# A two-layer decoder on eight cores: another fixed order of service for two groups and the weight preparation

**Profiler page.** One profiled execution on the slowest core, in us unless ns is written; L12 is line 12 of the kernel. 1 busy time (PEld: TensorE's weight loads), 2 busy tenths in 40 slices (PEclk: granted clock), 3 DMA queues, 4 the chain that ended last, 5 costly groups with the idle time before them and its releaser, 6 DMA issues.

```text
span 223.3 us, 5333 instructions; the slowest of 8 cores (216.8 to 223.3 us)
## 1 busy us (share of the span) xinstructions
PE 196.8 (88%) x2101; PEld 153.5 (69%) x2118; DVE 134.5 (60%) x373; ACT 94.6 (42%) x248; POOL 81.7 (37%) x110
## 2 busy tenths in 40 slices
PE   7988569789998999999998999977999979998870
PEld 2457334468786998999997896844587646887650
DVE  0367655922449768455854863477467565777963
ACT  2077233375433564555453446201537205635330
POOL 9409677333212755766445251010001010105161
PEclk9999999975799999999999999999999999999998
DMA  5916367450000140000021000141100210000000
GB/s 97 285 39 222 105 207 155 185 189 8 0 3 0 50 143 19 0 0 4 0 81 64 0 4 1 47 164 37 42 4 29 74 48 3 3 3 1 0 26 23
DMA packets 10249, 13.21 MB, mean 59 GB/s; under 512 B 1584, under 2 KB 7664, under 8 KB 10224
## 3 DMA queue, kind: packets, MB, share of 16 engines
q1 hardware_dynamic: 10224, 12.87, 18.9%
HBM read 7.78 MB, written 0.26 MB: 36 GB/s over the span
## 4 chain that ended last, share of the span: by engine, by line
PE 59%; DVE 20%; issue 4%; SPq 4%; ACT 4%; DMA 4%; POOL 3%; DVEq 0%; POOLq 0%; ACTq 0%
PE pair L729 8%; PE pair L575 7%; PE pair L750 7%; DVE row_max L1043 5%; PE pair L586 5%; PE pair L425 5%; PE pair L589 4%; PE pair L426 4%; PE pair L427 4%; PE pair L538 4%; DMA q_stack<-parts 4%; DVE x L971 2%; DVE work L1138 2%; PE pair L571 2%; PE pair L533 2%
## 5 line engine op out<-in xcount | busy, mean ns | idle before, releaser
L917 POOL TENSOR_TENSOR work<-work 128x256 f32<-128x256 f32 (+1 forms) x56 | 41.2, 736 | 46.8 <-DVE work L1138 39.7
L425 PE MATMUL pair<-xT_hi,w_lo 128*128 128x256 f32 (+1 forms) x116 | 37.7, 325 | 1.9 <-DVE work L1138 1.7
L832 ACT ACTIVATE work<-pair 128x256 f32<-128x256 f32 (+1 forms) x58 | 22.2, 383 | 38.4 <-PE pair L427 37.9
L1043 DVE TENSOR_REDUCE row_max<-pair 128x8 f32<-128x1024 f32 x24 | 28.4, 1219 | 11.7 <-PE pair L538 11.6
L1138 DVE SCALAR_TENSOR_TENSOR work<-work,pair 128x256 f32<-128x256 f32 (+1 forms) x58 | 23.6, 415 | 18.9 <-ACT work L833 18.6
L875 POOL TENSOR_TENSOR rstd<-var,half 128x2 f32<-128x2 f32 x12 | 8.3, 693 | 68.3 <-DVE var L966 68.3
L426 PE MATMUL pair<-xT_hi,w_hi 128*128 128x256 f32 (+1 forms) x116 | 32.6, 281 | 0.0
L427 PE MATMUL pair<-xT_lo,w_hi 128*128 128x256 f32 (+1 forms) x116 | 32.5, 280 | 0.0
L750 PE MATMUL pair<-busy 128*128 128x512 bf16 x103 | 30.4, 414 | 2.0 <-POOL half L869 1.3
L811 ACT ACTIVATE work<-pair 128x1024 f32<-128x1024 f32 (+1 forms) x30 | 24.9, 853 | 16.8 <-PE pair L575 16.5
L729 PE MATMUL pair<-plain,work 128*128 128x128 f32 (+1 forms) x192 | 28.5, 275 | 0.0
(11 more groups left out here) (138 smaller groups left out, 279.5 us busy)
## 6 DMA issues: line engine op xcount, KB each, us to landing
raw<-in_split SPq DMA_DIRECT2D x8, 352.0 KB, 4.7
k_stack<-parts SPq DMA_DIRECT2D x18, 128.0 KB, 2.3
q_stack<-parts SPq DMA_DIRECT2D x18, 128.0 KB, 2.1
plain<-in_plain SPq DMA_DIRECT2D x3, 384.0 KB, 4.3
plain<-in_plain SPq DMA_DIRECT2D x2, 320.0 KB, 4.6
raw<-in_split SPq DMA_DIRECT2D x2, 320.0 KB, 4.9
plain<-in_plain SPq DMA_DIRECT2D x2, 256.0 KB, 2.9
plain<-in_plain SPq DMA_DIRECT2D x1, 392.0 KB, 3.5
```

Of the source, the lines that this page charges most:

```text
L425: mm(out, wl, hi, start=True, stop=False)
L917: po.tensor_tensor(g.hidden_of(s, u)[0:n, :], g.gate[0:n, i, :], g.up[0:n, i, :], ALU.mult).then_inc(s.hid.sem, 1)
L1043: nc.vector.tensor_reduce(g.row_max[:, b, 2 * NG * hf:2 * NG * (hf + 1)], g.pair[hf][:].rearrange("p j (g k) -> p (j g) k", g=NG), AX, ALU ...
```

**Timings so far.**

- Time, median of 3 runs: 227.31 us (227.01 to 227.52)
- Span of the profiled execution, slowest core: 223.3 us (cores: 216.8 to 223.3)
- TensorE matmul, busy: 196.8 us, 88%
- TensorE weight load, busy: 153.5 us, 69%
- VectorE, busy: 134.5 us, 60%
- ScalarE, busy: 94.6 us, 42%
- GpSimd, busy: 81.7 us, 37%
- Chain that ended last: PE 59%, DVE 20%, issue 4%, SPq 4%, ACT 4%, DMA 4%, POOL 3%

**Reference program.**

```python
# layer 0
x = ln(x + linear_attention(x, Wqkv, bqkv, Wln, bln))           # no softmax, 128x128 state
x = ln(x + softmax_attention(x, ctx, Wq, Wk, Wv, Wo, biases))   # 16 heads of 8
x = ln(x + moe0(x))     # shared expert + top 1 of 7, all SwiGLU of width 352
# layer 1
x = ln(x + windowed_attention(x))                               # 16 heads, window of 64
x = ln(x + softmax_attention(x, ctx, Wq, Wk, Wv, Wo))
x = ln(x + moe1(x))     # shared expert of 128 + top 2 of 8 of width 64

def swiglu(h, w1, w2, w3):
    return (silu(h @ w1.T) * (h @ w3.T)) @ w2.T
```

**Modification.** Only the five strings of turns change. No instruction, tile, wait or transfer is added to or taken from the two groups or the weight program. Each string has the same number of turns of each program as before, except that TensorE's has 97 turns of the unread product in place of 114, of which the trace of before records 103.

```diff
--- before.py
+++ after.py
@@ -84,22 +84,22 @@
 
 ORDERS = {
     "SP":
-        "220022112220021122200122212222000000111100010100111111",
+        "222012100021221002121222222222000000111100100100111111",
     "PE":
-        "2222222222222222222222022222220010200101001011101101221222102022222122122222222202222202220201022221"
-        "2221222100110200000000000112021111110111000001100222000100000000010000100000011110000011000110111100"
-        "0111111000000000000000000000000000000110101111111110111000111111111111111111011111011011011111111110"
-        "0110000100111000000022000221021012212222212110111110011101110010211100000100001000220222221222212221"
-        "2210222110010010011111111110100010000100111110011111221111112121",
+        "2222222222222000202101100102110101011012221202202222212212222022222202202202210222201221221220012210"
+        "0000000001012011111101000001110001001222000000001000011100000001010011000101010110011011011000100000"
+        "0101000000100010101010100001110000111111111101100111111111111111101110111111001101111000201000110000"
+        "0001002001222201101222221110110110111101110100111222200001021000000012222022112122222222222101122000"
+        "01101111111110100100000101111111110111110001111",
     "ACT":
-        "0000100222111021101221002211222200221220010010222211110000000000101001110010110110000000000111101001"
-        "11111110111100000101100011111110000100011100110101011000001111111111",
+        "0000120011121102011001212220022100101020111001000220020001101020101021012101000101000101001110110021"
+        "11111110100201011020001011111100010001011210101001011000101011111111",
     "POOL":
-        "01020222110220122122222222222200000100000010100111011000000000010111111111111111110100100001011111",
+        "02100112012222221200020010020020010200111200210002010010110001101111211111111110122200100100111101",
     "DVE":
-        "2000000110010111110100110110000111100000000101000100100110110001000011101100011101110000000000000010"
-        "0110111100011111111001101101111111111000000000111010001011111111001000001110100000011110111000100011"
-        "11011110110111111",
+        "2000110001001110111001010110000111100000000011000011001011010100010100110101010100010010100100100110"
+        "0010011011101011111011100110101111110000100000111010001101111111100001101010000000011111110010010111"
+        "11011011111001101",
 }
```

**Outcome.** The kernel now needs 3.4% less time.

The changed kernel takes 219.36 us (218.56 to 220.42, four runs) against 227.42 us for the kernel before in the same session: a ratio of 0.966, 95% interval 0.958 to 0.974, so 8.1 us less (227.42 - 219.36). The forecast was 225.3 us with a range down to 221.5.

What follows compares the result with a forecast made beforehand. The prediction took the kernel as bound by a chain of short stages at its two ends and a full TensorE in the middle. Sum: 227.3 - 0.8 - 1.0 - 1.0 + 0.8 = 225.3 us, range 221.5 to 229.0.

Steps and rivals of the forecast that it cites:

- at the start 0.8 us back from a gap of 1.5: Start: first projection waits from 9.07 us (weights centred) to 10.59 us behind seven unread products; 0.8 us back.
- from 80 to 100 us TensorE is busy 19.48 of 20 us, so the order can win nothing there: Middle of the kernel, 80 to 100 us: TensorE is full, so a new order gains nothing there.
- seventeen unread products fewer, 4.1 us at most, a quarter credited: TensorE's string: 17 fewer unread products at 0.24 us each, most in gaps where a group waits anyway; 1.0 us gained.
- more overlap at the end, 1 us: Last 11.3 us, 6.3 us without TensorE: group 0 runs until four turns before the end, last chains overlap more; 1 us gained.
- 0.8 us lost to weight preparation in the experts and to new waits: Experts and new order: spread weight preparation can delay a SiLU product, some new waits behind the other group; 0.8 us lost.
- The strongest opposing case: Softmax stages: fewer unread products, a second low-clock stretch costs 5.1 us, time 230.4 us; slower by over 0.2% given 0.27.

**Why the direction was right and the size wrong.**

The forecast was 225.3 us, between 221.5 and 229.0, with 0.62 for faster. The kernel takes 219.36 us against 227.42. The direction was right; every term of the sum was mis-sized, and the largest effect, on the clock, was not foreseen.

**The main cause.** The 8.1 us are what is left of a larger gain. The new order of the two groups and the weights makes five of six stages of the group that ends last shorter as they stand, and the sixth, the second attention, at full clock. Medians of eight cores, before to changed: first attention 29.2 to 25.6 us, experts 0 62.4 to 60.5, third attention 34.2 to 33.6, last attention 29.0 to 28.7, experts 1 19.1 to 17.5. These five give 8.0 us (3.6 + 1.9 + 0.6 + 0.3 + 1.6). The second attention went from 42.2 to 46.2 us, because TensorE stood idle for 1.4 to 2.9 us behind a late transfer and its granted clock then fell: to 0.79 to 0.88 over the stage, from 0.88 to 0.96 before. With one query transfer of group 1 issued ahead of two weight loads on SyncE and nothing else changed, the clock there is 1.00, the stage takes 37.3 us, and the kernel 209.87 us. So one wait in the order took back about 9.5 us (219.36 - 209.87) of what the order as a whole won. With the wait kept and filled with unread products the kernel took 212.38 us, so about 7.0 of the 9.5 us go with the clock and 2.5 with the wait itself. Before also lost time to the clock in the second attention: its slower cores took 44.4 us there, and with the whole clock such a stage took 39.5 to 39.8 us in the kernel that has the new order of the groups in the first attention alone. The profiled executions tell less than the 8.1 us: their slowest cores are 4.7 us apart, as that of before was a short one (some 2.3 us under the median time) and that of the changed kernel a long one (1.1 us over it).

**Forecast: at the start 0.8 us back from a gap of 1.5.** Mis-sized. The first projection did start 1.2 us earlier (10.59 to 9.41), but group 1 left the first attention 3.6 us earlier. The step looked at TensorE's first products alone. It also left out that the gap in which seven unread products had run is now idle: on the slowest core the clock fell to 0.50 behind it, and the first four products took 2.90 us in place of 1.45. Before, GpSimd had three weight pieces in a row ahead of group 1's short operations: 3.19 us of low parts ahead of a 0.69 us power operation, which started 1.0 us after its input was there (0.1 us in the changed kernel, medians of eight cores). With the weight turns alone put back in the changed kernel, that operation waited 2.1 us, group 1 left at 31.4 us and the kernel took 223.84 us. Moving only that clump in the kernel before did not bring group 1 forward (29.9 us), nor did the new order of the groups with the old weight turns (30.8 us). So the new weight turns are needed and the new order of the groups does not do it alone; the weight turns alone have no time. The early start reaches the end where the clock holds: with the order of before put back through the first attention group 1 left at 29.2 us and the kernel took 213.58 us, 3.7 us more than the 209.87 us of the kernel that starts early and has no wait in the second attention.

**Forecast: from 80 to 100 us TensorE is busy 19.48 of 20 us, so the order can win nothing there.** Wrong. Experts 0 lost 1.9 us at a clock of 1.00 on all cores of both kernels. It follows the order of the groups, not that of the weights or the unread products: with the weight turns put back it stayed at 60.1 us, and with the unread products alone moved it was 63.0 us. Of the 1.9 us, 0.6 are TensorE time without a product: on the slowest cores 1.4 us in this stage before (62.8 - 61.4) and 0.8 us after (60.5 - 59.7). The rest may be how much of group 0's neighbouring stages falls into it; that was not taken apart.

**Forecast: seventeen unread products fewer, 4.1 us at most, a quarter credited.** Mis-sized: nothing. With the unread products alone moved and cut to 97 the kernel took 229.2 us beside 229.28. The busy time on record did not fall either, 30.6 us against 30.4 (97 recorded products against 103, at 432 and 414 ns). Here the place of an unread product counted, and not how many there were.

**Forecast: more overlap at the end, 1 us.** Right in kind, 1.6 us in size. The new order from experts 1 on, alone, gave 17.4 to 17.6 us for that stage on every core and a ratio of 0.991 (0.987 to 0.994). Fewer of group 0's blocks stand between group 1's normalisation and the low half that its projections need (2.48 to 1.44 us).

**Forecast: 0.8 us lost to weight preparation in the experts and to new waits.** The kind was right and the size far off. The weight pieces in the experts cost little: experts 0 took 60.5 us with them and 60.1 us with the weight turns put back. The new wait was 1.4 to 2.9 us of idle TensorE, and with what it did to the clock it cost 9.5 us. The strongest opposing case named in the forecast was a second stretch at a low clock, for 5.1 us, because fewer unread products leave TensorE less busy. A longer stretch did come, but fewer unread products did not bring it: with their cut alone in the kernel before, the second attention took 39.3 us, and with seven more at the start of the changed kernel it took 219.82 us. Yet the case was near: TensorE was less busy, by the wait, and nine more unread products put into the gap, right ahead of the first scores of group 1, brought 212.38 us at a clock of 1.00.

**The clock, by rows.** In the changed kernel TensorE is busy 2.27 of 4 us from 34 to 38 us; from 38 to 44 us the granted clock is 0.64 and from 44 to 50 us 0.50, the lower of its two levels (1.2 of 2.4 GHz). From 50 to 58 us it is still 0.58, though TensorE is busy all the time. With the gap gone it is busy 3.80 of 4 us and the clock stays at 1.00, the upper level. The Trainium skill, page "TensorE: Matmul & The Clock Gate", section "HAM oscillation — how this bites in real kernels", describes such a case: a wait for a transfer lets the clock fall and the work behind it starts slow. The traces agree in kind, with a gap of 2.14 us here where the page's example waits for 3 to 5 us, and the run with the gap filled by unread products shows that it is the idle TensorE that counts. The same page, section "What's actually happening", names two states, 1.2 and 2.4 GHz. The trace agrees: stretches that lie within one state show 0.50 and 1.00, and 0.64 is a stretch with a change in it.

**Why the transfer was late.** SyncE issues in the order of its string, and group 1's transfer stood behind two weight loads. That made it late twice. It was issued 1.8 us after the transfer before it (33.26 and 31.48 us) in place of 0.65 us; of the 1.8 us only 0.3 are the first load's wait for a weight piece from GpSimd, and most is the issuing of the loads. And it took longer from issue to landing: 5.0 us on core 0 and 4.3 to 6.0 us on the eight cores, against 2.5 us and 2.1 to 2.7 us when issued ahead of the loads. The loads landed at 37.1 and 38.0 us and the transfer at 38.3, so most of the lateness is in the landing, not in the issue. The Trainium skill, page "DMA: Bandwidth & Descriptors", section "Anatomy of one DMA — SWDGE (gpsimd) path", says that a wait on a semaphore is made by the issuing sequencer, not by the DMA engines. The rows agree, here for SyncE: what stands behind the load in SyncE's string waits those 0.3 us with it.

**What to carry to other kernels.**

When two chains share in-order engines, judge a new order by when the last chain leaves each stage, with the granted clock beside it, on all cores and not only on the slowest. Look for bulk work (weight pieces, prefetch loads) that stands ahead of a short operation or a small transfer of the critical chain, and move it behind, but follow the clump to its new neighbour. A large load ahead of a small transfer can delay its landing more than its issue, so read both. A wait of 2 us on TensorE cost 9.5 us here, since the clock fell behind it: remove the wait, or if it can't be removed, fill it with unread products there, not elsewhere.

**What had not been expected of the hardware.**

How much hangs on one short gap. A gap of 2.14 us on core 0 was followed by 17 us at the low clock in full work (10 to 20 us on the cores), and a kernel with the early start undone (29.2 in place of 25.6 us) was 5.8 us faster than the one with it, since it had no such gap. Nor is that wait the only way to a fall: with the weight turns put back the transfer was issued 0.65 us behind the one before it, with no load between them, yet seven of eight cores ran the second attention at 0.78 to 0.85. On one of them TensorE was busy 2.34 of 4 us from 40 to 44 us, between several short gaps, and the clock was 0.54 from 44 to 48 us. The fall is not certain either: with seven more unread products at the start one core of eight waited too and kept 1.00, taking 38.9 us where the other seven took 45.0 to 49.1. And the clock's losses differ from core to core of one execution: before, the same second attention took 39.9 us on one core and 44.4 us on another.
